# Attention over 16 heads of width 8: maxima's scores from six part pairs, two heads in two row halves

### What is the reference?

```python
def _L0_attn_b_ref(x, Wq, Wk, Wv):
    N, S, D = x.shape            # 8, 512, 128
    H = NUM_HEADS                # 16
    hd = D // H                  # 8
    q = (x @ Wq.T).reshape(N, S, H, hd).transpose(0, 2, 1, 3)
    k = (x @ Wk.T).reshape(N, S, H, hd).transpose(0, 2, 1, 3)
    v = (x @ Wv.T).reshape(N, S, H, hd).transpose(0, 2, 1, 3)
    energy = jnp.einsum('nhqd,nhkd->nhqk', q, k)
    attn = jax.nn.softmax(energy / jnp.sqrt(jnp.float32(hd)), axis=3)
    out = jnp.einsum('nhql,nhld->nhqd', attn, v)
    return out.transpose(0, 2, 1, 3).reshape(N, S, D)
...
x = x + _L0_attn_b_ref(_layernorm(x, axis=-1), L0_attn_b_Wq, L0_attn_b_Wk, L0_attn_b_Wv)
```

### What was edited?

The scores for maxima use six of the nine part pairs, 48 rows; those of an even head lie in the stack's lower rows 0 to 47, those of an odd head in rows 64 to 111. Two heads of one tile are scored one after the other, each in its half of the rows, into two neighbouring banks, and one reduction takes the maxima of both banks. The shifted scores still use all nine pairs and the shift rows. The ring of scores has two pairs of banks, that of shifted scores two banks; the weighted sums are made in two column halves of 256 queries, one after each pair of shifted scores. Odd and even heads are stacked by separate transfers: 36 for a half stack in place of 18, with one for clearing shift rows dropped, and six in place of three for shift rows. The fills of the stacks' unused rows, on ScalarE, are eight smaller ones in place of two, and the first transfer of a buffer waits for its four.

```diff
-PAIRS = [(i, j) for i in range(3) for j in range(3)]
-ONES = len(PAIRS) * HD
+MAIN_PAIRS = [(0, 0), (0, 1), (1, 0), (1, 1), (0, 2), (2, 0)]
+PAIRS = MAIN_PAIRS + [(1, 2), (2, 1), (2, 2)]
+MAIN = len(MAIN_PAIRS) * HD
+PAIR_ROWS = ([n * HD for n in range(len(PAIRS))],
+             [HALF_ROWS + n * HD for n in range(6)] + [HALF_ROWS - (3 - n) * HD for n in range(3)])
+MAIN_ROWS = (0, HALF_ROWS)
+SHIFT_ROWS = (len(PAIRS) * HD, HALF_ROWS - 3 * HD - 3)
 SLOTS = 16
-RING = 3 + SLOTS * TILES
-SCORE_BANKS = 3
-SHIFTED_BANKS = 3
+PER_SLOT = TILES // 2
+RING = 2 + SLOTS * PER_SLOT
+SCORE_PAIRS = 2
+SHIFTED_BANKS = 2
 TAKE_V = 2
 TAKE_QK = 5
-QK = TAKE_QK * TILES + 1
-STACKS = 16 * (2 * len(PAIRS) + 1)
+QK = TAKE_QK * PER_SLOT + 1
+STACKS = 16 * 4 * len(PAIRS)
+LOWERS = 16 * 6
+FILLS = 4
...
 def heads_fill(act, m, f):
 
 
-    wide = [HALF_ROWS, f.qs_words.shape[1]]
-    act.activation(f.qs_words[P - HALF_ROWS:P, :], m.zeros[P - HALF_ROWS:P, 0:1].to_broadcast(wide), ACT.Copy).then_inc(f.stack_cleared, 1)
-    act.activation(f.ks_words[P - HALF_ROWS:P, :], m.pair[P - HALF_ROWS:P, 0:1].to_broadcast(wide), ACT.Copy).then_inc(f.stack_cleared, 1)
+    lower, upper = slice(0, HALF_ROWS), slice(HALF_ROWS, P)
+    for h in range(2):
+        for words, value in ((f.qs_words, m.zeros), (f.ks_words, m.pair)):
+            act.activation(words[upper, h, :, :], value[upper, 0:1].unsqueeze(2).to_broadcast([HALF_ROWS, NHEADS, S // 2]), ACT.Copy).then_inc(f.stack_cleared, 1)
+            act.activation(words[lower, h, 1:NHEADS:2, :], value[lower, 0:1].unsqueeze(2).to_broadcast([HALF_ROWS, HALF_HEADS, S // 2]), ACT.Copy).then_inc(f.stack_cleared, 1)
...
-    def scores(now, head, tile, with_qk):
-        value, bank = ring(now, score_place(head, tile, with_qk))
+
+    def scores(now, slot, n, with_qk):
+        value, bank = ring(now, score_place(slot, n, with_qk))
+        head, tile = score_heads(slot, n)
         h = now[1] % 2
         pe.wait_ge(f.ring_read, value + 1)
-        pe.matmul(m.bank[bank][:, :], f.qs[:, h, head, tile * P:(tile + 1) * P], f.ks[:, h, head, :],
-                  start=True, stop=True).then_inc(f.ring_made, 1)
+        for odd in range(2):
+            rows_of = slice(MAIN_ROWS[odd], MAIN_ROWS[odd] + MAIN)
+            pe.matmul(m.bank[bank + odd][:, :], f.qs[rows_of, h, head + odd, tile * P:(tile + 1) * P], f.ks[rows_of, h, head + odd, :],
+                      start=True, stop=True).then_inc(f.ring_made, 1)
 
     def shifted_scores(b, slot, j):
         group, tile, h = slot // 4, slot % 4, b[1] % 2
         item, head = (b[1] * SLOTS + slot) * 4 + j, 4 * group + j
         if item >= SHIFTED_BANKS:
             pe.wait_ge(f.exps, item + 1 - SHIFTED_BANKS)
-        pe.matmul(m.bank[5 + item % SHIFTED_BANKS][:, :], f.ks[:, h, head, tile * P:(tile + 1) * P], f.qs[:, h, head, :],
+        pe.matmul(m.bank[6 + item % SHIFTED_BANKS][:, :], f.ks[:, h, head, tile * P:(tile + 1) * P], f.qs[:, h, head, :],
                   start=True, stop=True).then_inc(f.scored, 1)
 
-    def weighted_sums(b, slot):
+    def weighted_sums(b, slot, part):
         group, tile, h = slot // 4, slot % 4, b[1] % 2
-        if tile == 0:
-            pe.wait_ge(f.out_kept, count(b, 4, group + 1))
-        pe.wait_ge(f.exps, (b[1] * SLOTS + slot + 1) * 4)
+        columns = slice(part * (S // 2), (part + 1) * (S // 2))
+        if part == 0:
+            if tile == 0:
+                pe.wait_ge(f.out_kept, count(b, 4, group + 1))
+            pe.wait_ge(f.exps, (b[1] * SLOTS + slot + 1) * 4)
         for j in range(4):
-            last = pe.matmul(m.bank[1][32 * j:32 * j + 32, :], f.v[:, h, tile, 4 * group + j, :], f.p[:, slot % 2, j, :],
-                             start=tile == 0, stop=tile == 3)
-        last.then_inc(f.summed, 1)
+            last = pe.matmul(m.bank[1][32 * j:32 * j + 32, columns], f.v[:, h, tile, 4 * group + j, :], f.p[:, slot % 2, j, columns],
+                             start=tile == 0 and part == 0, stop=tile == 3 and part == 1)
+        if part == 1:
+            last.then_inc(f.summed, 1)
...
-            for tile in range(TILES):
+            for n in range(PER_SLOT):
+                if former and n == 0 and slot % HALF_HEADS == 0:
+                    pe.wait_ge(f.lowered[slot // HALF_HEADS], count(former, LOWERS, LOWERS))
+                if former:
+                    shifted_scores(former, slot, 2 * n)
+                    shifted_scores(former, slot, 2 * n + 1)
                 if now:
-                    scores(now, slot, tile, bool(new))
-                if former and tile == 0 and slot % HALF_HEADS == 0:
-                    pe.wait_ge(f.lowered[slot // HALF_HEADS], count(former, 48, 48))
-                if former:
-                    shifted_scores(former, slot, tile)
-                if former and slot and tile == 2:
-                    weighted_sums(former, slot - 1)
+                    scores(now, slot, n, bool(new))
+                if former and slot:
+                    weighted_sums(former, slot - 1, n)
...
-    def maxima(now, head, with_qk):
-        for tile in range(TILES):
-            value, bank = ring(now, score_place(head, tile, with_qk))
-            dve.wait_ge(f.ring_made, value + 1)
-            dve.reduce_max(f.maxima[:, tile, head:head + 1], m.bank[bank][:, :], AX_X).then_inc(f.ring_read, 1)
-        if head % HALF_HEADS == HALF_HEADS - 1:
-            dve.wait_ge(f.ring_read, value + 1 + SCORE_BANKS)
+    def maxima(now, slot, with_qk):
+        for n in range(PER_SLOT):
+            value, bank = ring(now, score_place(slot, n, with_qk))
+            head, tile = score_heads(slot, n)
+            dve.wait_ge(f.ring_made, 2 * (value + 1))
+            dve.reduce_max(f.maxima[:, tile, head:head + 2], m.banks[:, bank:bank + 2, :], AX_X).then_inc(f.ring_read, 1)
+        if slot % HALF_HEADS == HALF_HEADS - 1:
+            dve.wait_ge(f.ring_read, value + 1 + SCORE_PAIRS)
...
             sp.wait_ge(made, value)
-            for pair, parts in enumerate(PAIRS):
-                for n, stacked in ((0, f.qs), (1, f.ks)):
-                    if parts[n] == part:
-                        if b[1] == 0 and (pair + 1) * HD > HALF_ROWS:
-                            sp.wait_ge(f.stack_cleared, 3)
-                        sp.dma_start(stacked[pair * HD:(pair + 1) * HD, h, heads, :],
-                                     f.part[rows_of, n, part, :]).then_inc(f.stacked[half], 16)
-        sp.dma_start(f.qs[ONES:ONES + 3, h, heads, :], f.nothing[0:3, :].unsqueeze(1).to_broadcast([3, HALF_HEADS, S])).then_inc(f.stacked[half], 16)
+            if b[1] < 2:
+                sp.wait_ge(f.stack_cleared, FILLS * (b[1] + 1))
+            for odd in range(2):
+                for pair, parts in enumerate(PAIRS):
+                    for n, stacked in ((0, f.qs), (1, f.ks)):
+                        if parts[n] == part:
+                            row = PAIR_ROWS[odd][pair]
+                            sp.dma_start(stacked[row:row + HD, h, heads.start + odd:heads.stop:2, :],
+                                         f.part[rows_of.start + odd:rows_of.stop:2, n, part, :]).then_inc(f.stacked[half], 16)
 
     def lower(b, half):
 
         h, heads = b[1] % 2, slice(half * HALF_HEADS, (half + 1) * HALF_HEADS)
         sp.wait_ge(f.less_parted, count(b, 2, half + 1))
         for part in range(3):
-            sp.dma_start(f.qs[ONES + part:ONES + part + 1, h, heads, :], f.less[:, part, :]).then_inc(f.lowered[half], 16)
+            for odd in range(2):
+                row = SHIFT_ROWS[odd] + part
+                sp.dma_start(f.qs[row:row + 1, h, heads.start + odd:heads.stop:2, :], f.less[odd:HALF_HEADS:2, part, :]).then_inc(f.lowered[half], 16)
```

More of the change, by code:

```diff
@@ L986, with score_place, score_heads @@
 HALF_HEADS = NHEADS // 2
-PAIRS = [(i, j) for i in range(3) for j in range(3)]
-ONES = len(PAIRS) * HD
+MAIN_PAIRS = [(0, 0), (0, 1), (1, 0), (1, 1), (0, 2), (2, 0)]
[5 more added lines that the diff above has]
+SHIFT_ROWS = (len(PAIRS) * HD, HALF_ROWS - 3 * HD - 3)
 SLOTS = 16
-RING = 3 + SLOTS * TILES
-SCORE_BANKS = 3
-SHIFTED_BANKS = 3
+PER_SLOT = TILES // 2
+RING = 2 + SLOTS * PER_SLOT
+SCORE_PAIRS = 2
+SHIFTED_BANKS = 2
 TAKE_V = 2
 TAKE_QK = 5
-QK = TAKE_QK * TILES + 1
-STACKS = 16 * (2 * len(PAIRS) + 1)
+QK = TAKE_QK * PER_SLOT + 1
+STACKS = 16 * 4 * len(PAIRS)
+LOWERS = 16 * 6
+FILLS = 4
 def ring(b, n):
[L1001 to L1006, removed]
+    item = b[1] * RING + 1 + n
+    return item, 2 + 2 * (item % SCORE_PAIRS)
+def score_place(slot, n, with_qk):
+    n += slot * PER_SLOT
     if slot >= TAKE_V:
         n += 1
-    return n + 2 if slot >= TAKE_QK and with_qk else n
+    return n + 1 if slot >= TAKE_QK and with_qk else n
+def score_heads(slot, n):
+    return slot // 2 * 2, slot % 2 * PER_SLOT + n
 def heads_fill(act, m, f):
-    wide = [HALF_ROWS, f.qs_words.shape[1]]
```

(75 more changed lines are left out.)

### What did one profiled run look like?

How to read it: one execution, slowest core, us unless ns; L and a number is a source line. 1 busy time by engine, 2 the same in 40 slices (tenths; PEclk the granted TensorE clock), 3 DMA queues, 4 the chain that set the end, 5 groups by cost and what they waited for, 6 DMA issues and landing times. The chain is left out here.

```text
span 2157.5 us, 28456 instructions
## 1 busy us (share of the span) xinstructions
PE 1647.5 (76%) x8402; PEld 972.8 (45%) x8402; DVE 1663.4 (77%) x3350; ACT 1058.8 (49%) x2010; POOL 1095.8 (51%) x874
## 2 busy tenths in 40 slices
PE   5636957999999995965556975888898798884792
PEld 2315951323333334954345942344344344343691
DVE  6986568888888854556885667999999989998564
ACT  4442660766666783637743633453453453431461
POOL 5634761112222014752227774666666666675776
PEclk8765986999999996977867987898798898896896
DMA  8803233333333301231013620000000000000363
GB/s 249 124 0 54 78 90 51 45 47 46 41 42 42 40 2 44 79 109 26 0 41 95 173 82 6 0 1 1 1 0 0 0 0 0 0 0 19 116 168 103
DMA packets 150618, 108.69 MB, mean 50 GB/s; under 512 B 16744, under 2 KB 141936, under 8 KB 150352
## 3 DMA queue, kind: packets, MB, share of 16 engines
q1 hardware_dynamic: 137296, 80.00, 18.4%
q0 software_dynamic: 13184, 27.06, 4.1%
HBM read 42.97 MB, written 44.38 MB: 40 GB/s over the span
## 5 line engine op out<-in xcount | busy, mean ns | idle before, releaser
L1849 POOL TENSOR_TENSOR m_hc<-m_state,bc 128x512 f32<-128x512 f32 x256 | 377.8, 1476 | 223.4 <-DVE m_state L1783 223.4
L1207 DVE TENSOR_REDUCE maxima<-banks 128x1 f32<-128x512 f32 x512 | 320.5, 682 | 34.5 <-PE banks L1044 33.3
L1706 ACT ACTIVATE banks<-banks,rates 128x512 f32<-128x512 f32 x256 | 168.7, 661 | 340.2 <-PE banks L1544 339.6
L1160 ACT ACTIVATE h_p<-banks 128x512 f32<-128x512 f32 x512 | 274.7, 597 | 114.0 <-PE banks L1052 112.2
L1783 DVE TENSOR_TENSOR_SCAN m_state<-banks,m_drive 128x512 f32<-128x512 f32 x256 | 311.4, 1217 | 24.0 <-ACT banks L1706 21.3
L432 ACT ACTIVATE hid<-banks,slot 128x128 f32<-128x128 f32 x708 | 211.0, 366 | 142.8 <-PE banks L351 142.2
L351 PE MATMUL banks<-xt,slot 128*128 128x128 f32 x1416 | 217.9, 291 | 24.2 <-issue 20.2
L1044 PE MATMUL banks<-ks,qs 128*128 128x512 bf16 x512 | 205.4, 404 | 40.0 <-DMA qs<-nothing 22.7
L621 DVE TENSOR_TENSOR ys<-banks,slot 128x128 f32<-128x128 f32 x262 | 76.4, 292 | 170.7 <-PE banks L359 165.0
L359 PE MATMUL banks<-slot,hid 128*128 128x128 f32 x1416 | 207.7, 283 | 0.0
L351 PEld LDWEIGHTS banks<-xt,slot 128*128 128x128 f32 x1416 | 190.5, 203 | 32.3 <-issue 28.0
(11 more groups left out here) (629 smaller groups left out, 3217.6 us busy)
## 6 DMA issues: line engine op xcount, KB each, us to landing
xg<-sorted_x SPq DMA_DIRECT2D x38, 256.0 KB
sorted_y<-ys SPq DMA_DIRECT2D x38, 256.0 KB
qs<-part SPq DMA_DIRECT2D x144, 64.0 KB
ks<-part SPq DMA_DIRECT2D x144, 64.0 KB
sorted_x<-zeros SPq DMA_DIRECT2D x3, 1984.0 KB, 15.6
xg<-rows SPq DMA_DIRECT2D x20, 258.0 KB
t1w<-in_t1w SPq DMA_DIRECT2D x16, 256.0 KB, 5.8
yg<-home SPq DMA_DIRECT2D x16, 256.0 KB
```

The costliest lines, as they stand in the source:

```text
L1160: act.activation(f.p[:, slot % 2, j, :], m.bank[5 + item % SHIFTED_BANKS][:, :], ACT.Exp, scale=1.0 / math.sqrt(HD)).then_inc(f.exps, 1)
L1207: dve.reduce_max(f.maxima[:, tile, head:head + 1], m.bank[bank][:, :], AX_X).then_inc(f.ring_read, 1)
L1706: act.activation(m.bank[2 + n % 2][:, :], m.bank[2 + n % 2][:, :], ACT.Exp, scale=f.rates[:, col:col + 1]).then_inc(f.decays, 1)
L1849: pool.tensor_tensor(f.hc[:, n % 8, :], f.state[:, n % 4, :], f.bc[:, now[1] % 2, 1, :], ALU.mult).then_inc(f.weighed, 1)
```

### What were the times without the change?

| | |
|---|---|
| median of three runs | 2158.15 us (2156.47 to 2162.04) |
| profiled execution's span | 2157.5 us |
| TensorE, VectorE, ScalarE, GpSimd busy over the span | 76%, 77%, 49%, 51% |
| attention: first and last start of a score matmul for maxima | 328.3 us, 771.6 us |
| from 440 to 640 us: TensorE, VectorE, ScalarE, GpSimd busy | 185.67, 165.40, 134.62, 40.42 us of 200 |
| same stretch: granted TensorE clock, DMA share | 1.00, 0.32 |

### What was predicted before the run?

The prediction took SyncE's doubled transfers, and the waits on them, to bound the rounds: 33 us over six rounds plus about 20 at the start, less a few at the end, 50 us slower: 2208 us, range 2160 to 2235.

### Faster or slower?

Change in run time: +2.9%.

The changed kernel took 2220.32 us (median of four runs, 2218.64 to 2224.71) against 2157.31 us for the kernel before in the same comparison: a ratio of 1.0293, 95% interval 1.0274 to 1.0312, 63 us slower. The profiled execution took 2224.71 us, its span is 2222.7 us.

What follows compares the result with a forecast made beforehand.

Steps and rivals of the forecast that it cites:

- The price of a transfer: On SyncE's queue: an issue holds it about 0.61 to 0.65 us, for 64 KB just as for 8 KB.
- The strongest way to the other side: SyncE's queue: issue price falls with halved transfers, 29 us a batch, rounds up to 8 us shorter, about 2105 us; faster 0.17.
- The round: Rounds with a next batch: queue and waits in series make about 63 us, 5 or 6 us more than before.
- The extra over six rounds: Six rounds, each 5 or 6 us longer through the queue and its waits: 33 us in all.
- The start: Stage's start: first half ends 11 us later, behind fills; second half holds the next batch up again; about 20 us.
- The last rounds: The last two rounds of the stage: they give a few microseconds back.
- By itself that would bring a batch towards the vector engine's own 48 us: Engines: paired score matmuls, two-bank reductions and shorter weighted sums would bring a batch towards 48 us, transfers left aside.

### Why was the prediction right in its direction, and what it mis-sized?

The main cause of the 63 us is the number of transfers on SyncE's queue. Odd and even heads lie in different rows, so each half stack is 36 transfers instead of 18; each holds the queue about 0.61 us whether it moves 64 KB or 32 KB, and in every round ScalarE, and TensorE behind it, waits for the last of them. Splitting the transfers alone, on the kernel before, made it 82 us slower (2241.0 us). Taking a third of the transfers out of the changed kernel, with the same instructions on the engines, took 58 of its 63 us away (2162.0 us; the three smallest products are left out of the shifted scores there, and their bytes with them; the split alone kept all bytes).

**The price of a transfer** was taken as fixed, from 8 KB and 64 KB transfers that both held the queue 0.61 to 0.65 us. That held: 0.606 us for 32 KB. The strongest way to the other side, a price that falls with the size, at about 2105 us, fell with it.

**The round** was worked out as second half 24, landing 3, three slots 9, first half 24, shifts 4, "about 63 us" (the five terms add to 64). It measured 63.4 on average, by that mechanism: the queue writes the second half, ScalarE waits 5 to 8 us at slot 5 for the landing, and the queue then idles 7.9 us until slot 7's shifted scores are done. In one steady round the terms were 23.7, 1.7, 10.0, 23.4 and 3.9 us, 62.7 in all: the landing was taken too long and the three slots too short, and these two misses cancel. Moving the projection from slot 5 to slot 8, with all 36 transfers kept, brought the rounds to 58.2 us and the kernel to 2190.6 us, so the order of these waits cost some 30 of the 63 us. The extra over six rounds, forecast at 33 us, was 36.8.

**The start** was forecast 20 us late and was 22.6: the first transfer behind the fills (7 us), the first scores at 344.3 instead of 328.3 us, the next batch's high parts at 369.2 instead of 344.5.

**The last rounds** were to give a few microseconds back. That step failed: the round without a new batch took 4.2 us longer, where 3 us less stood in the sum. TensorE was idle for 0.93 us ahead of its slot 0 and 1.56 us ahead of slot 8. The profile names no releaser for these two, but slots 0 and 8 need shift rows that the queue writes behind a half stack, and each time TensorE starts 1.2 to 1.4 us after the last of their transfers has left the queue. After them pairs of matmuls took up to 1.09 us instead of 0.60, at granted clocks of 0.72 (782 to 788 us) and 0.71 (810 to 814 us). With the split alone, in the old order of scores, that round was 5.9 us longer too, so the new order is not needed for it. Against the sum that is 7.2 us; with the start's 2.6 and the rounds' 3.8 it makes the difference between the 50 us forecast and 63.

**"By itself that would bring a batch towards the vector engine's own 48 us"** was the wrong step of the reading: it is where the forecast saw what the change does to the engines lead, if the queue allowed it. The vector engine wasn't the limit behind the queue: TensorE was, and the change gives its slots next to nothing. With 24 transfers for a half stack, where no engine waits for a stack in a steady round, TensorE is busy for 192 of 200 us and the vector engine for 165. The kernel before starts its matmuls of a slot 0.215 us apart (timeline of TensorE, kernel before):

```profile
520.87 1.07 PE L1061 MATMUL banks<-h_p,h_v 128*32 128x512 f32 x8
521.86 0.39 PE L1044 MATMUL banks<-ks,qs 128*128 128x512 bf16 x1
522.09 0.38 PE L1052 MATMUL banks<-qs,ks 128*128 128x512 bf16 x1
...
523.69 1.06 PE L1061 MATMUL banks<-h_p,h_v 128*32 128x512 f32 x8
```

From the sums at 520.87 to those at 523.69 are 2.82 us a slot. In the kernel after, undisturbed, half a slot reads:

```profile
455.57 0.60 PE L1069 MATMUL banks<-qs,ks 128*128 128x512 bf16 x2
456.10 0.39 PE L1061 MATMUL banks<-ks,qs 48*128 48x512 bf16 x2
456.42 0.64 PE L1080 MATMUL banks<-h_p,h_v 128*32 128x256 f32 x8
456.99 0.61 PE L1069 MATMUL banks<-qs,ks 128*128 128x512 bf16 x2
```

That is 1.42 us, 2.84 a slot. The row halves do run side by side: the pair holds TensorE for 0.32 us, against 0.53 when both heads use the same rows. What they save is lost around them. Between shifted scores, row halves and column strips (the weighted sums, 32 columns to a head) TensorE changes its shape six times a slot instead of twice. Where the starts show it, ahead of the row halves, a change takes about 0.1 us: a pair of shifted scores holds TensorE for 0.53 us there, against 0.43 for two matmuls 0.215 us apart. With both heads in common rows and 18 transfers, the kernel stayed at 2201.0 us; giving the scores for maxima 72 rows instead of 48, too many for a row half, took 0.1 us off each half slot and brought it to 2179.7 us. The page "TensorEngine Tiling (Array Packing)" of the Trainium skill, under "Key Properties", says that a change of tiling mode drains TensorE. These two runs agree, with 0.1 us for a half slot as the price of the one change that they take away; the prices of the others were not measured apart.

The forecast had read TensorE as the fullest engine, 186 of 200 us, and yet took the vector engine's 48 us as the round's lower end: it gave TensorE's own time after the change no term. The same slip stood in the forecast for 24 transfers, 51 us a round and 2129 us; the rounds took 54.9 us and the kernel 2162. With that few transfers the whole change is worth 2.4 us a round against the kernel before, not 8. Whether the sums' column halves (twice 0.57 us, against 0.99 us for the whole before) cost by themselves was not tried apart.

### What carries over to other kernels?

Count the transfers that a new layout needs, not its bytes, multiply by the issue time that the queue's rows show, and lay the sum beside a round; then follow which engine waits for the last of them, since a queue that is only as full as the round still stretches it when two of its waits stand in series. When a change packs matmuls side by side, read the spacing of the starts over a whole group of matmuls: the gain of the packed pair and the loss at each change of shape stand in the same rows. Read the pace that is to be improved in the kernel before over the same kind of group: here it was 2.82 us a slot before and 2.84 after, so there was nothing to gain.

### What did the runs show of the hardware?

A transfer of half the bytes held the queue equally long but the DMA engines much shorter. With the transfers split and nothing else changed, the stretch from 440 to 640 us shows a DMA share of 0.14 at 37 GB/s; before it is 0.32 at 42 GB/s, and 0.29 at 40 GB/s with 18 transfers in the changed kernel. The transfer engines were thus far from full when the queue gated the kernel. What makes the share fall was not tried. The page "DMA: Bandwidth & Descriptors" of the Trainium skill, under "Issuing engines are not separate DMA queues", calls the sequencer's time to initiate a DMA usually small relative to the DMA itself. For one transfer that can be held against the changed kernel: the last of a half stack holds the queue 0.61 us, and ScalarE, which waits for its landing, goes on 2.3 us after its start (486.93 to 489.25 us). It does not carry over to 36 in a row, which take 23.7 us to issue and 1.7 us more to land.

The waits also cost clock. After TensorE's wait at slot 5 in an early round of the changed kernel (3.15 us until 427.85 us), the granted clock was 0.67 from 428 to 432 us, a mix of the levels of 2.4 and 1.2 GHz. From 440 to 640 us it was 0.93, against 1.00 in the kernel before and in the run with 24 transfers, which has no such wait. With the projection moved to slot 8 TensorE still stops once a round, for 1.88 us until 459.29 us, and the clock from 460 to 464 us is 0.50, the lower level; over the same 200 us it is 0.94. No run separates what the lower clock cost from what the waits cost.
